# Layer 0's scattered rows added into three DRAM tables in turn instead of four

### What does this kernel compute?

```python
# layer 0: rows = src, cols = dst, vals = edge_weight
x_hyp = tanh(|x|) * x / |x|
gamma = 2.0 / clip(1.0 - sum(x_hyp * x_hyp, axis=-1), EPS)
gx = gamma * x_hyp
num = segment_sum(vals[:, None] * gx[cols], rows)            # 128 values for each node
den = segment_sum(vals * (gamma[:, 0] - 1.0)[cols], rows)    # 1 value for each node
two_mean = num / (sign(den) * clip(abs(den), DEN_EPS))
x = layernorm(x + logmap0(mobius_scalar_mul(0.5, two_mean)))
```

### What does the change do?

The four chunks of a group go to three tables in turn: chunk `k` of slot `s` goes to table `(4s + k) mod 3`, and before it GpSimd waits for the scatter three chunks back instead of four. The waits count landed scatters of each table; ScalarE's wait before it writes a row buffer covers the same scatters as before. Two tables are filled with zeros from ScalarE's queue and one from SyncE's. Each block loads three tables, and VectorE's first addition covers one table's block (910 elements in each partition) where it covered two (1820). The path for edges outside the window, not taken with this input, is changed alike.

```diff
 SLOTS = 6
+TABS = 3
 TURNS = (NG - 1) // SLOTS
...
         tables = [table0] + [nc.dram_tensor(f"table{n}", [NPAD, D], f32).ap() for n in (1, 2, 3)]
-        sums0 = [nc.dram_tensor(f"sums0_{k}", [NPAD + P, T0W], f32).ap() for k in range(KC)]
+        sums0 = [nc.dram_tensor(f"sums0_{k}", [NPAD + P, T0W], f32).ap() for k in range(TABS)]
         expert_rows = nc.dram_tensor("expert_rows", [EROWS, D], f32).ap()
...
-        parts0 = part(shared, 0, (2, KC, TB * T0W)).rearrange("p s k (t d) -> p s k t d", d=T0W)
-        sum0 = part(shared, 2 * KC * TB * T0W, (2, TB * T0W)).rearrange("p s (t d) -> p s t d", d=T0W)
+        parts0 = part(shared, 0, (2, TABS, TB * T0W)).rearrange("p s k (t d) -> p s k t d", d=T0W)
+        sum0 = part(shared, 2 * TABS * TB * T0W, (2, TB * T0W)).rearrange("p s (t d) -> p s t d", d=T0W)
...
         taken, weighted, combined, rows_ready = sem("taken"), sem("weighted"), sem("combined"), sem("rows_ready")
-        scattered = [sem(f"scattered{k}") for k in range(KC)]
+        scattered = [sem(f"scattered{k}") for k in range(TABS)]
         sum_in = [sem("sum_in0"), sem("sum_in1")]
...
         chunk_in = [sum_in[0], sum_in[1], window_in[0], window_in[1]]
-        CHUNK0 = [16 * KC * (NB // 2)] * 2 + [16 * (2 * TURNS + 1), 16 * 2 * TURNS]
+        CHUNK0 = [16 * TABS * (NB // 2)] * 2 + [16 * (2 * TURNS + 1), 16 * 2 * TURNS]
         r_in, ROWS0 = packed, len(PIECES) * 16 * DTURNS
...
-            for k in range(KC):
-                eng.wait_ge(scattered[k], 16 * NG)
+            for k in range(TABS):
+                eng.wait_ge(scattered[k], 16 * -(-(NG * KC - k) // TABS))
             flag = eng.value_load(any_extra[0:1, 0:1], min_val=0, max_val=NT)
...
             sp.dma_start(table0[NPAD:NPAD + WIN, :], zeros[:, :]).then_inc(pad_zero, 16)
-            for k in range(KC // 2, KC):
+            for k in range(2, TABS):
                 sp.dma_start(sums0[k].rearrange("(p t) d -> p (t d)", p=P).rearrange("p (n m) -> p n m", m=3 * T0W),
...
                 after(sp, staged, b - 1)
-                for k in range(KC):
+                for k in range(TABS):
                     sp.dma_start(parts0[:, s, k, :, :], sums0[k][0:NPAD, :].rearrange("(p t) d -> p t d", p=P)[:, tiles(b), :])\
...
                 for k in range(KC):
-
+                    t, earlier = (s * KC + k) % TABS, turn * (SLOTS * KC // TABS) + (s * KC + k) // TABS
                     if not isinstance(g, int):
-                        apart(pool, scattered[k], 16 * g)
-                    elif g:
-                        pool.wait_ge(scattered[k], 16 * g)
-                    add_rows(rows0[:, s % 3, k, :], idx[:, s, k:k + 1], k, scattered[k])
+                        apart(pool, scattered[t], 16 * earlier)
+                    elif earlier:
+                        pool.wait_ge(scattered[t], 16 * earlier)
+                    add_rows(rows0[:, s % 3, k, :], idx[:, s, k:k + 1], t, scattered[t])
                 for k in range(KC):
-                    add_rows(rows0[:, 0, k, :], idx[:, 0, k:k + 1], k, z_sent)
-                end_dmas(z_sent)
+                    add_rows(rows0[:, 0, k, :], idx[:, 0, k:k + 1], k % TABS, z_sent)
+                    end_dmas(z_sent, 1)
                 pool.sem_inc(z_done, 1)
-            pool.wait_ge(sums_zero, 16 * KC)
+            pool.wait_ge(sums_zero, 16 * TABS)
             rounds(pool, scatter)
...
             act.wait_ge(pool_const, 2)
-            for k in range(KC // 2):
+            for k in range(2):
                 act.dma_start(sums0[k].rearrange("(p t) d -> p (t d)", p=P).rearrange("p (n m) -> p n m", m=3 * T0W),
...
                     weigh(g + 1, (s + 1) % SLOTS)
-                for k in range(KC):
-                    after(act, scattered[k], 16 * (g - 2))
+                for t in range(TABS):
+                    landed = (s * KC - 2 * KC - 1 - t) // TABS + 1
+                    if not isinstance(g, int) or g > 2:
+                        act.wait_ge(scattered[t], (turn * (SLOTS * KC // TABS) + landed) * 16)
                 act.wait_ge(combined, g + 1)
...
             columns(0, 0)
-            dve.wait_ge(sums_zero, 16 * KC)
+            dve.wait_ge(sums_zero, 16 * TABS)
             spans(dve, compare)
...
-                dve.wait_ge(sum_in[s], 16 * KC * (turn + 1))
-                dve.tensor_tensor(parts0[:, s, 0:2, :, :], parts0[:, s, 0:2, :, :], parts0[:, s, 2:4, :, :], ALU.add)\
+                dve.wait_ge(sum_in[s], 16 * TABS * (turn + 1))
+                dve.tensor_tensor(parts0[:, s, 0, :, :], parts0[:, s, 0, :, :], parts0[:, s, 2, :, :], ALU.add)\
                     .then_inc(half_staged, 1)
```

More of the change, by code:

```diff
@@ L737, in _, with end_dmas @@
                       allow_small_or_imprecise_dtypes=True).then_inc(consts_made, 1)
-            def end_dmas(s):
-                pool.wait_ge(s, 16 * KC)
+            def end_dmas(s, n=KC):
+                pool.wait_ge(s, 16 * n)
                 pool.dma_reset(range(s.num, s.num + 1))
```

### What does the profiler show before the change?

The page is one execution under the profiler, slowest core; times in us unless marked ns, Lnnn a source line. Parts: engine busy times, 40 slices in busy tenths (PEclk is TensorE's granted clock), DMA queues, the critical chain, the costliest instruction groups (busy, mean ns, idle before and its releaser), DMA issues. The chain is left out here.

```text
span 7942.0 us, 132979 instructions
## 1 busy us (share of the span) xinstructions
PE 5262.4 (66%) x33652; PEld 3716.4 (47%) x33653; DVE 3827.1 (48%) x17654; ACT 1976.5 (25%) x5480; POOL 5251.1 (66%) x4303
## 2 busy tenths in 40 slices
PE   0666666666666666088888446900888884788885
PEld 0455555555555455055544445700554443555444
DVE  3886666767777675622322553325223226223225
ACT  1333334444444453311110002302111102010003
POOL 0688888888888888266666553175666664666664
PEclk5898888888888986588898557955889985898997
DMA  8577777777667775666655104713455553455542
GB/s 214 53 74 69 71 75 80 84 89 91 94 97 101 101 105 71 213 195 211 204 166 164 34 33 136 191 46 93 147 160 167 166 169 106 145 159 168 170 157 82
DMA packets 942951, 982.36 MB, mean 124 GB/s; under 512 B 203852, under 2 KB 825779, under 8 KB 942538
## 3 DMA queue, kind: packets, MB, share of 16 engines
q0 software_dynamic: 309984, 274.81, 28.2%
q1 hardware_dynamic: 294780, 521.05, 20.6%
q10 hardware_dynamic: 337774, 181.63, 8.0%
HBM read 622.06 MB, written 337.58 MB: 121 GB/s over the span
## 5 line engine op out<-in xcount | busy, mean ns | idle before, releaser
L790 POOL DMA_INDIRECT sums<-work,idx x1564 | 2474.7, 1582 | 713.4 <-issue 273.7
L757 POOL DMA_INDIRECT work<-table,src_t x2169 | 2197.4, 1013 | 1090.0 <-issue 629.0
L1295 PE MATMUL pp<-shared 128*128 128x408 bf16 (+7 forms) x10584 | 2186.5, 356 | 692.3 <-issue 348.6
L1295 PEld LDWEIGHTS pp<-shared 128*128 128x128 bf16 x10584 | 1042.1, 104 | 1670.7 <-issue 840.0
L1727 DVE TENSOR_TENSOR acc<-acc,pp 128x80 f32 x543 | 128.1, 236 | 1843.2 <-remote 1155.9
L1277 PE MATMUL pp<-work 128*128 128x80 f32 x4338 | 661.5, 299 | 215.9 <-issue 98.4
L1277 PEld LDWEIGHTS pp<-work 128*128 128x128 f32 x4338 | 654.6, 219 | 295.4 <-issue 247.9
L1192 PE MATMUL pp<-acc 128*128 128x130 f32 x3128 | 540.7, 326 | 336.2 <-ACT work L943 296.1
L1192 PEld LDWEIGHTS pp<-acc 128*128 128x128 f32 x3128 | 473.4, 230 | 354.5 <-issue 354.5
L1014 ACT ACTIVATE shared<-shared 128x128 bf16<-128x128 f32 x588 | 179.2, 305 | 1718.8 <-DVE shared L1734 726.7
L960 ACT ACTIVATE shared<-pp 128x441 bf16<-128x441 f32 (+18 forms) x1086 | 546.9, 550 | 113.2 <-PE pp L1231 78.6
(11 more groups left out here) (316 smaller groups left out, 7091.3 us busy)
## 6 DMA issues: line engine op xcount, KB each, us to landing
shared<-counts SPq DMA_DIRECT2D x84, 840.0 KB
shared<-counts SPq DMA_DIRECT2D x42, 882.0 KB
work<-table,src_t POOLq DMA_INDIRECT x2169
shared<-counts SPq DMA_DIRECT2D x42, 819.0 KB
shared<-counts SPq DMA_DIRECT2D x42, 808.5 KB
shared<-counts SPq DMA_DIRECT2D x42, 798.0 KB
shared<-counts SPq DMA_DIRECT2D x42, 756.0 KB
shared<-counts SPq DMA_DIRECT2D x42, 714.0 KB
```

What stands on the lines that cost most here:

```text
L757: pool.indirect_dma_start(out=msg[:, i % SLOTS, k, :], out_offset=None, in_=table, in_offset=bass.IndirectOffsetOnAxis(ap=src_t[:, at:at + ...
L790: pool.indirect_dma_start(out=sums0[k], out_offset=bass.IndirectOffsetOnAxis(ap=picked, axis=0), in_=rows, in_offset=None, bounds_check=NP ...
L1295: i = pe.matmul(bank[c][:, 0:COLS[n]].rearrange("p (k w) -> p k w", w=PACK * w), x3[:, b % 2, h, part3, :], ring[:, q % RING, 0:TB * COLS[ ...
```

### What were the times without the change?

| what | value |
|---|---|
| profiled execution's own time | 7943.56 us |
| its span in the profile | 7942.0 us |
| granted TensorE clock, mean | 0.81 |
| busy share: PE, DVE, ACT, POOL | 66%, 48%, 25%, 66% |
| layer 0's scatters, `L790` POOL, 1564 of them | 2474.7 us busy, 1582 ns each |
| first and last of them start at | 233.2 us, 3192.1 us |
| loads of the tables, `L618`, are issued | 3200.8 to 3270.5 us |
| HBM read and written over the span | 622.06 MB, 337.58 MB |

### What happened to the run time?

The edit cost 0.64% of the run time.

Measured beside each other, the kernel before takes 7936.76 us (median of 8 runs) and the changed kernel 7988.11 us (median of 8, 7983.35 to 8000.03): ratio 1.0064, 95% interval [1.0053, 1.0075], 51 us slower where 41 us less was forecast. The profiled execution spans 7970.4 us and took 7972.01 us.

A forecast was written before the change was run, and what follows sets the result against it. GpSimd's issuing was taken to bound the scatter loop (0 us), transfers the loading (19 us saved), and zero fills the start (22 us saved). Together 7936 - 41 = 7895 us, between 7878 and 7922.

The forecast's parts named there:

- The step that failed: Scatter loop: landing after at most 3.69 us against 5.57 us allowed leaves about 1.9 us, so 0 us lost.
- The way to the other side: Scatter loop: late landings or longer gaps, 0.05 us on each of 1564, 78 us, giving 7973 us; slower chance 0.06.
- The other half of that sentence: Scatter loop: the new counts of the waits lengthen the gap between scatters, the alternative cause of the same 78 us.
- The start: Zero fill before the first scatter: one fill less, 6.59 MB, on the path to that scatter, 22 us saved.
- The loading: Loading of the sums, bound by transfers at 351 GB/s: one table less, 6.52 MB, 19 us saved.
- The sum of the ends: Start and loading of the sums: 22 us and 19 us saved, together 41 us.

### Why was the prediction wrong?

The forecast was 41 us less: nothing lost in the loop of 1564 scatters, 22 us won at the start, 19 us won where the tables are loaded. Measured was a ratio of 1.0064, 51 us more. Below, chunks 0 to 3 are the four scatters of a group, a store of counts is the transfer that ScalarE issues once in nearly every group, and a gap is long when GpSimd stands idle for over 0.35 us between two scatters.

**The main cause.** GpSimd must not start a scatter into a table before the previous one into it has landed. Four tables leave 7.43 us for that, three leave 5.57 us. The fourth scatter of a group typically lands 3.5 to 4 us after its start, but ScalarE issues a store of counts (236 KB at 424 us, mostly more later on), most often within a few tenths of a microsecond of the start of chunk 1's scatter, and then chunk 1 (sometimes chunk 0) is often late: 158 of 402 scatters that had a store issued between 1.0 us before and 1.3 us after their start landed later than the 5.57 us, and 6 of the other 1159. In the measured pair the gaps between scatters held 99.4 us beyond their normal 0.30 us each instead of 10.5 us, and the loop went from 2958.9 to 3044.2 us, +85 us. With four tables kept and only the shorter distance asked for, the kernel took 43 us more than the one before (ratio 1.0056), and 36 us more in a second measurement (1.0042). With the stores of counts cut to 3 of 14 blocks, the changed kernel took 29 us less than the one before (0.9958): the gaps held 2.9 us. With the store issued ahead of ScalarE's wait for the landed scatters, the late landings went with it to all four chunks: 45, 11, 41 and 35 long gaps before chunks 0 to 3, where the changed kernel had 135, 2, 0 and 27.

**The step that failed** is the one that put the loop's loss at nothing. It took one landing as typical of all: a scatter "landed after at most 3.69 us. About 1.9 us is left, so I expect the loop to keep its pace." The 3.69 us was right for the scatter it was read from. But that was the fourth of its group, and ScalarE's wait, from which it was read, nearly always ends with the fourth: 378 such readings in the kernel before, median 3.62 us, only three above 5.57 us, and these three stand beside long gaps of GpSimd that waited for a chunk 1 (ScalarE's copy at 2739.57 us, GpSimd's gap ended at 2739.19). ScalarE issues the store of counts right after that wait, so the chunk that is read has landed before that store begins, and the next chunk 3 starts only later (3.72 us after the store in the stretch at 424 us). The chunk that meets the store is not the one that is read. With the store issued ahead of the wait, a chunk 3 could meet it, and the same reading then gave a median of 4.54 us and up to 8.21, against 3.63 us where no store was beside it. The tail had left a sign in the profile of the kernel before: nine gaps of up to 2.63 us between scatters, each one before a chunk 1, showed that some landings took longer than even 7.43 us.

**The way to the other side** was named: bursts of the count stores delay landings, 0.05 us on each of 1564 scatters. Measured is (99.4 - 10.5) / 1564 = 0.057 us each. That the size fits so well is in part luck: when the changed kernel was measured again, its gaps held 40.6 us in all. The mechanism was on record, and a slower kernel was given a chance of 0.06. The other half of that sentence, longer gaps from the new counting, did not come: the common gap is 0.30 us in both kernels.

**The start** was right: one zero fill less was to bring the first scatter 22 us forward. It came 25.6 us earlier in the profiles of the pair, and 18 to 19 us earlier in the changed kernel than in two kernels with four fills measured together with it (201.5 against 219.9 and 220.4 us). VectorE's longest wait for the stores of `table0` fell from 50.51 to 20.62 us in the pair, and stood at 42.6 and 23.2 us in the later set.

**The loading** of three tables in place of four was right in its way and too large in size: 19 us forecast at the old rate, 12.1 us measured from the last scatter to layer 1's first gather, and about 14 us in the later set (164.2 against 178.2 and 177.7 us). A block came every (3276.4 - 3207.8) / 13 = 5.28 us before and every (3324.6 - 3266.3) / 13 = 4.48 us after, where a quarter less would be 3.96 us. The DMA engines were busy 0.85 to 0.89 of the time in place of 0.97, at about 309 GB/s in place of 351: with three loads in each of two blocks under way, the transfers do not fill the engines as before. Which wait opens the holes was not tried.

**The sum of the ends** was tested by itself: the changed loop with four tables filled and loaded took 35 us more than the changed kernel. So the trade is 35 us won at the ends against a loss in the loop: 43, 36 and 37 us over the kernel before in three measurements of kernels that have the shorter distance and no gain at the ends, and 85 us between the loops of the first pair of profiles. When the changed kernel was measured a second time beside the one before, the ratio was 1.0002 [0.9993, 1.0012]; its loop took 2987 us, not 3044 us. The direction of the loss is shown, and its size differs between measurements. In the larger one the transfers were slower: the same 309984 packets of queue q0 took 27.8% of the changed kernel's span and 26.4% in the second measurement, and a zero fill landed after 76.2 us and 65.9 us. That this made more landings late is likely and was not tested, and why the transfers were slower stays open.

That the waits are needed at all is how the Trainium skill has it (DMA: Bandwidth & Descriptors, Rules for kernel authors): an accumulating DMA reads its destination and writes it later, and another write that lands in between is lost. No run here left a wait out. The same page says, under "Issuing engines are not separate DMA queues", that DMAs begun by ScalarE, SyncE or GpSimd run on the same 16 DMA engines and interleave. The traces fit this: with the store on ScalarE's queue cut to 3 of 14 blocks the long gaps between GpSimd's scatters fell to 10, from 78 and 164 in two measurements of the changed kernel, and the packets of queue q0, as many as before, took 23.8% of the span instead of 26.3% with the store whole but moved, measured in the same set.

### What carries over to other kernels?

The number of buffers in a ring of accumulating DMAs sets how late the latest landing may be, so it must be chosen by the tail of the landings at every place in the pattern, not by the one that a neighbouring engine happens to wait for. If the event that is read also triggers the burst that does the harm, the reading is taken at the quiet moment. Idle times of the tight engine above their usual value, few as they are, show the tail: here nine in 1564.

### What did the runs show of the hardware?

- A scatter-add of 128 rows of 520 bytes occupied GpSimd for 1.55 us, the next followed 1.86 us after its start, and the fourth of each group, where the landing can be read, typically landed 3.5 to 4 us after its start. One beside a store of counts was waited for until 9.8 us after its start (2729.37 to 2739.19 us in the kernel before, chunk 1 of two groups in a row).
- With a store of 105 to 525 KB issued by ScalarE between 1.0 us before and 1.3 us after a scatter's start, the scatter landed later than 5.57 us in 158 of 402 cases in one profile of the changed kernel and in 72 of 389 in another; without one, in 6 of 1159 and 6 of 1172.
- The number of DRAM tables into which the scatters go showed no price of its own: three and four with the same distance differed by 1.4 us in 8000.
- The same kernel's loop of scatters took 3044 us in one measurement and 2987 us in another, while the issue of one scatter took 1.55 us in both. The DMA engines were busy 0.70 of the time at 87 GB/s in the first and 0.68 at 89 GB/s in the second (1240 to 2240 us).
